# Opening the PSUM banks of the edge matrix with 16 columns instead of clearing them over 512

### What is the reference?

```python
    def _spmm(vals, row, col, h, n_nodes):
        msgs = vals[:, None] * h[col]
        return jax.ops.segment_sum(msgs, row, num_segments=n_nodes, indices_are_sorted=True)
...
        for _ in range(LAYERS):                     # LAYERS = 3, h is [3125, 256]
            h = _spmm(vals, row, col, h, n_nodes)
            h = _l2_normalize(h)
            acc = acc + h
        return acc / (LAYERS + 1)
```

### Which lines change?

A batch from the third on opens each of its four banks with a first-flag product of 16 columns and no longer with one of 512. Slots that no step of a batch writes then keep old values. Three operations are added to the tables: where a batch begins with a window that the batch before did not touch, the carry is taken from a slot of zeros. The zero rows behind the last window are no longer stored ahead of the first window (from a tile that GpSimd cleared), but after all windows, in the first pass of layer 0, from the zero slot of `win`; the load of the last chunk waits for them.

```diff
+            link(v.memset(fresh[:, 0:1], 0.0))
+            link(v.tensor_tensor(fresh[:, 1:s.NB], base[:, 1:s.NB], by_batch[:, 0:s.NB - 1, B - 1], ALU.subtract))
+            link(v.scalar_tensor_tensor(moved[:], fresh[:], float(B), moved[:], ALU.mult, ALU.add))
             link(v.memset(fields[:], 0.0))
...
+        PAD_AT = 14
...
             first = s.W * CW
-            sp.wait_ge(tabs, 3)
-            sp.dma_start(a_dram.rearrange("i (c n) l -> (i c) (n l)", c=CW)[first:s.CH * P, :],
-                         zeros[0:s.CH * P - first, :]).then_inc(padded, 16)
-
...
-            sp.wait_ge(padded, 16)
+            def pad():
+
+                for done in stored:
+                    sp.wait_ge(done, 16 * NB)
+                sp.dma_start(a_dram.rearrange("i (c n) l -> (i c) n l", c=CW)[first:s.CH * P, :, :],
+                             win[0:s.CH * P - first, 0, B * LO:(B + 1) * LO].unsqueeze(1).broadcast_to(
+                                 [s.CH * P - first, s.HI, LO])).then_inc(padded, 16)
...
+                if j == CH - 1:
+                    sp.wait_ge(padded, 16)
                 load(0, j)
                 if j in LAST:
                     store(LAST[j], LAST[j] % WINS)
+                if j == PAD_AT:
+                    pad()
...
-            g.memset(zeros[:], 0.0).then_inc(tabs, 1)
...
-            pool.wait_ge(tabs, 4)
+            pool.wait_ge(tabs, 3)
...
-            pe.wait_ge(tabs, 5)
+            pe.wait_ge(tabs, 4)
...
+                wide = 16 if late(b, 2) else 512
                 for bank in range(BANKS):
-                    mm(ps_w[:, u, bank * 512:(bank + 1) * 512], none[:, 0:P], none[:, :],
+                    mm(ps_w[:, u, bank * 512:bank * 512 + wide], none[:, 0:P], none[:, 0:wide],
                        start=True, stop=False, skip_group_check=True)
```

More of the change, by code:

```diff
@@ L128, in phase_tables @@
         moved = sb("moved", [1, s.NB])
+        fresh = sb("fresh", [1, s.NB])
         fields = sb("fields", [1, s.NB, 2 * s.ROW])
@@ L412, in phase_layers @@
         ps = ctx.enter_context(nc.psum_tensor("ps_rows", [P, NBANK, 2 * D], F32))
-        zeros = a_raw[:].rearrange("p u c -> p (u c)")
         block = ctx.enter_context(nc.Block())
```

### Where does the old version spend its time?

One profiled execution on the slowest core, in us unless ns is written; L12 is line 12 of the kernel. 1 busy time (PEld: TensorE's weight loads), 2 busy tenths in 40 slices (PEclk: granted clock), 3 DMA queues, 4 the chain that ended last, 5 costly groups with the idle time before them and its releaser, 6 DMA issues. The chain is left out here.

```text
span 1531.1 us, 31223 instructions
## 1 busy us (share of the span) xinstructions
PE 1287.0 (84%) x9256; PEld 1118.2 (73%) x9295; DVE 1118.9 (73%) x1940; ACT 881.1 (58%) x1935; POOL 249.3 (16%) x232
## 2 busy tenths in 40 slices
PE   4578888888799999999999999999474699999900
PEld 1467776676588888888888888888472699999900
DVE  8888999999586666666666565666557688989768
ACT  1678888888655556545556554555231566666512
POOL 1300000000000000000000000000260578788600
PEclk8799999999999999999999999999755799999955
DMA  5088888888886666566666566666140687334384
GB/s 183 33 205 203 202 211 197 204 205 208 209 241 192 187 182 187 165 189 185 183 185 183 162 182 197 183 186 183 36 167 1 209 265 239 104 107 105 89 284 145
DMA packets 225440, 267.35 MB, mean 175 GB/s; under 512 B 15763, under 2 KB 168066, under 8 KB 225298
## 3 DMA queue, kind: packets, MB, share of 16 engines
q1 hardware_dynamic: 211932, 240.41, 55.9%
q0 software_dynamic: 7680, 20.98, 4.8%
q10 hardware_dynamic: 5760, 5.25, 1.4%
HBM read 175.51 MB, written 91.07 MB: 174 GB/s over the span
## 5 line engine op out<-in xcount | busy, mean ns | idle before, releaser
L822 PE MATMUL ps_rows<-h_both,a_high 128*128 (+1 forms) x1875 | 507.3, 399 | 12.5 <-DVE h_both L667 6.9
L662 DVE TENSOR_TENSOR a_low<-a_raw,a_high 128x640 fp32r<-128x640 f32 x375 | 305.7, 824 | 237.2 <-ACT a_high L556 234.2
L556 ACT ACTIVATE a_high<-a_raw 128x640 fp32r<-128x640 f32 x375 | 274.4, 740 | 289.7 <-PE ps_rows L825 267.7
L822 PEld LDWEIGHTS ps_rows<-h_both,a_high 128*128 128x128 f32 x1875 | 331.1, 191 | 70.8 <-ACT halves L570 14.4
L825 PEld LDWEIGHTS ps_rows<-h_both,a_low 128*128 128x128 f32 x1875 | 276.5, 191 | 32.7
L825 PE MATMUL ps_rows<-h_both,a_low 128*128 (+1 forms) x1875 | 285.0, 283 | 0.0
L799 PEld LDWEIGHTS ps_w<-lo_hot,key_w 128*128 128x128 bf16 x2736 | 197.0, 98 | 80.2 <-issue 79.1
L799 PE MATMUL ps_w<-lo_hot,key_w 128*128 128x160 bf16 x2736 | 212.5, 235 | 43.4 <-issue 35.6
L538 ACT ACTIVATE win<-ps_w 128x480 f32<-128x480 f32 x304 | 148.7, 575 | 55.2 <-DMA a_rows<-win 29.5
L646 DVE TENSOR_TENSOR key_w<-key_hot,tab_marks 128x1536 bf16<-128x1536 bf16 (+1 forms) x228 | 174.0, 819 | 0.0
L972 POOL MEMSET all_ones<- 128x800 f32 x1 | 0.8, 764 | 1047.8 <-POOLq L341 1047.8
(11 more groups left out here) (230 smaller groups left out, 1630.0 us busy)
## 6 DMA issues: line engine op xcount, KB each, us to landing
a_raw<-a_rows SPq DMA_DIRECT2D x375, 320.0 KB, 3.2
a_rows<-win SPq DMA_DIRECT2D x228, 240.0 KB, 3.6
w_raw<-in_L_ffn_w SPq DMA_DIRECT2D x32, 512.0 KB
a_rows<-win SPq DMA_DIRECT2D x76, 180.0 KB
b_t<-in_L_ffn_b ACTq DMA_DIRECT2D x40, 128.0 KB
hf<-in_x SPq DMA_DIRECT2D x1, 3072.0 KB
x<-in_x SPq DMA_DIRECT2D x1, 3072.0 KB
tokens<-hf SPq DMA_DIRECT2D x4, 768.0 KB
```

What stands on the lines that cost most here:

```text
L556: a.activation(a_high[:, u, :], a_raw[:, u, :], ACT.Copy).then_inc(high_split, 1)
L662: v.tensor_tensor(a_low[:, u, :], a_raw[:, u, :], a_high[:, u, :].bitcast(F32), ALU.subtract).then_inc(low_split, 1)
L822: nc.tensor.matmul(ps[:, banks[w][r], :], a_high[:, u, r * P:(r + 1) * P], both, start=first, stop=False, skip_group_check=True)
```

### How long did it take before?

| | before |
|---|---|
| median of 3 runs | 1531.0 us (1527.31 to 1534.55) |
| profiled execution: its time, its span | 1532.8 us, 1531.1 us |
| granted TensorE clock, mean of the span | 0.924 |
| busy share of the span: TensorE, VectorE, ScalarE | 84%, 73%, 58% |
| DMA, mean over the span | 175 GB/s |
| four clears of a bank (x304 in all) | 380 ns each in the median, one starting some 0.22 us behind the other |
| the tables' last VectorE operation starts | 46.14 us |
| first one-hot of the edge matrix | 49.53 us |
| last eviction of the edge matrix starts | 410.8 us |

### What did the forecast say?

In the edge-matrix stage, the stores of finished windows (203 GB/s) and the loop of engines were taken to run at nearly the same pace. Sum: 1531 - 13 - 4 + 5 + 1 = 1520 us, range 1507 to 1530.

### Did it help?

New time over old: 1.0056, so slower.

| | before | after |
|---|---|---|
| median (28 runs each) | 1531.1 us (1527.3 to 1536.0) | 1539.0 us (1533.7 to 1593.4) |
| ratio to before, 95% interval | | 1.0056 (1.0041 to 1.0071) |
| span of the profiled execution | 1531.1 us | 1538.0 us |

The kernel became slower by 0.56%, about 8 us. The forecast was 1520 us. The 1593.4 us is one slow execution, with a granted clock of 0.80; the ratio leaves it out, and the longest of the others took 1552.5 us.

The account below looks back on a forecast made before the run.

Parts of the forecast that it names:

- The stores start near 60 us and the stage ends about 13 us earlier: Edge-matrix stage: with the zero rows gone from the queue's start, stores start about 13 us earlier, counted as -13 us.
- The shorter clears give 4 us: Edge-matrix batches: shorter clears give at most VectorE's 14.4 us of waiting; with the store queue close behind, 4 us counted.
- The tables cost 1 us: Building of the tables: three short VectorE operations in a chain add 0.7 us, entered as +1 in the sum.
- The zero rows cost some 5 us in the first pass, at the 203 GB/s of the stage: First pass of layer 0: storing about 0.95 MB there adds some 5 us if the pass waits on transfers.
- The other side, 1541 us, if the zero rows take their 21 us again: First pass of layer 0: chunk 24's load waits, TensorE idles and loses clock; about 1541 us; slower by over 0.5%: 0.08.

### Why was the prediction wrong?

The main cause of the measured outcome: the zero rows behind the last window, 74 rows and 0.95 MB, are one transfer that used two of the 16 DMA engines (a share of 0.12 at 51 GB/s, and 41 to 44 GB/s after the change) and took over 20 us. At the start it held the stores back; the change moved it into the first pass of layer 0, where the loads stood behind it in the sync queue. The issue of the first of them lasted 20.6 us, and TensorE idled for 18.2 us. With the zero rows cut into 64 and 10 rows, and nothing else altered, the changed kernel kept its engines busy (a share of 1.00 while they moved), TensorE waited 1.7 us, and it took 1522.2 us instead of 1539.0 us.

Point by point:

- *The stores start near 60 us and the stage ends about 13 us earlier.* The start was right (59.68 us instead of 74.18 us); the layers began 10.3 us earlier in this pair of traces. With the clears back at 512 columns and the stores still starting early (60.50 us), they began at 398.7 us, 13.5 us earlier than before, so that gain does not need the short opening. The kernel before, with only its zero rows cut into 64 and 10 rows, took 1519.1 us in the median of four executions, 12 us less. But the gain does not always last to the end of the stage: in the profiled executions of the two kernels with cut rows, each the slowest of its kind, the layers began at 413.2 and 415.1 us, with stores that had started at 62.26 and 60.00 us.
- *The shorter clears give 4 us.* They gave none that the runs resolve. They lay under the 1.9 us that pass between the carry and the first product while the sequencer reads a batch's places (1.43 us in the median), and these were 1.9 us after the change as well (1.44 us for the reading). With the clears back at 512 columns, and the rest of the change kept, the kernel took 1537.7 us against 1539.0 us. The prediction saw this wait and said that the clears lie under it "at least in part", and still counted 4 us.
- *The tables cost 1 us.* The last operation of the tables moved by 1.2 us (46.14 to 47.36 us), but the first one-hot only by 0.16 us (49.53 to 49.69 us): GpSimd's normalisation, 10.97 us from 38.39 us on, ends later than the tables do.
- *The zero rows cost some 5 us in the first pass, at the 203 GB/s of the stage.* This is the step that failed. It should have been sized by the same transfer in the same trace: issued at 53.32 us, with the next store let go at 74.18 us. That is 20.9 us for 0.95 MB, or 45 GB/s. The stores whose 203 GB/s were taken instead are shaped otherwise (parts of 32 and 24 partitions) and up to four of them are in flight. The term was +18.2 us of idle time and 2.3 us at a lower clock behind it, not +5. Read from the two traces, the terms at the end of the layers are -10.3 + 18.2 + 2.3 = +10 us; the last group of the layers indeed starts 10.3 us later.
- *The other side, 1541 us, if the zero rows take their 21 us again.* This is what happened in kind, and slower by over 0.5% was given a chance of 0.08. Nothing in the profile spoke for a faster transfer at the new place, so it deserved far more. That its time came within 2 us of 1539.0 us is partly luck: 1541 is the forecast of 1520 us and 21 us, which counts 5 and 21 us for the zero rows and a gain of 4 us for the clears, where 20.5 us and none that the runs resolve were measured. One detail of it was wrong: the load that came late was the one of step 15, the first behind the zero rows in the queue, and not that of chunk 24, the last one, which waits for them by its semaphore. With the zero rows on ScalarE's queue it was chunk 24 after all, TensorE waited 14.7 us there, and the kernel took 1532.7 us.

The Trainium skill has a rule for the share of two engines, on its page "DMA: Bandwidth & Descriptors", section "Why a DMA increments its semaphore by 16 and not by 1": a transfer is spread over the largest number of engines up to 16 that divides its slowest dimension on both sides. By that rule it is 2 for 74 rows, 16 for 64 and 10 for 10. The traces agree: 0.12 of the engines with 74 rows, 0.90 with 64 and 10. No other cut was tried.

The same page, in "Queues, rings and completion order", says that each DMA engine takes the descriptors of a ring in their order, and that the sync queue and ScalarE's queue have a ring each on the same engines. With the second the runs agree: the loads got through when the zero rows went by the other queue. The first alone is not what the trace shows for the loads behind the zero rows: the sync queue was busy with the issue of one load for 20.6 us and issued the next four only behind it, and the engines that the zero rows did not use moved next to nothing meanwhile (41 to 44 GB/s for all 16). Why that issue lasted so long stays open.

### What carries over to other kernels?

A transfer that moves out of one wait takes its duration along: size it at the new place by its own issue and landing in the trace, not by the rate of its neighbours, and look at what is issued behind it on the same queue. A DMA share of 0.12 while something waited for a transfer meant few engines here, and cutting 74 rows into 64 and 10 was the cure: 17 us in the changed kernel and, by the medians, 12 us in the kernel before. The clears ran while the sequencer was still reading the places of the next products, so shortening them only lengthened TensorE's wait for issue, from 27.5 to 49.9 us of 200 us.

### What was not expected of the hardware?

- Behind the 74-row transfer the issue of one load on the same queue lasted 20.6 us instead of 0.33 us. During the last 12 us of the transfer all 16 engines together moved 41 to 44 GB/s, and up to 393 GB/s right after.
- Issued from another queue, the same transfer let the loads pass (waits of 0.7 to 2.1 us for the loads of steps 19 to 23), and itself took 31 us instead of some 22.
- TensorE's busy time in the edge-matrix stretch fell from 171.4 to 140.4 us of 200, with the same batches in it; the granted clock there was 0.98 instead of 1.00.
- TensorE's sequencer took 1.4 us in the median to read the places of one batch, and 1.7 us in the profiled executions of the two kernels with cut zero rows, whose batches came at 4.7 and 4.8 us instead of 4.5 us.
